# Written-out loop, lanes half a batch apart and a two-pass rounding in the second layer's feed-forward

## The chip, the cores and the metric

The kernel runs on one core of a Trainium2 chip. That core has five engines with instruction queues of their own: TensorE (PE in the profile, its weight loads PEld), VectorE (DVE), ScalarE (ACT), GpSimd (POOL) and SyncE (SP). Each works through its queue in order, and they wait for one another by semaphores. The metric is the device time of one execution of the whole program in microseconds (us), as the median of several runs.

## The reference

The program is a decoder of four layers on x of 8 batches x 256 rows x 128 columns; every sublayer is `x = x + f(layernorm(x))`. The change lies in one of twelve sublayers, the feed-forward of the second layer, in which activations are rounded to 8 bits per row and weights to three values:

```python
def _weight_quant(w):
    scale = 1.0 / jnp.clip(jnp.mean(jnp.abs(w)), 1e-05)
    wq = jnp.clip(jnp.round(w * scale), -1.0, 1.0) / scale
    return w + jax.lax.stop_gradient(wq - w)

def _act_quant(x):
    scale = 127.0 / jnp.clip(jnp.max(jnp.abs(x), axis=-1, keepdims=True), 1e-05)
    xq = jnp.clip(jnp.round(x * scale), -128.0, 127.0) / scale
    return x + jax.lax.stop_gradient(xq - x)

def _bitlinear(x, w):
    return jnp.einsum('bsi,oi->bso', _act_quant(x), _weight_quant(w))
gate = jax.nn.silu(_bitlinear(x, w_gate))
up = _bitlinear(x, w_up)
return _bitlinear(gate * up, w_down)
```

The inner width is 512.

## The kernel before

Each sublayer is a stage with its own tiles and semaphores; between stages all engines meet at a barrier. Names in the profile begin with the stage: `l1f` is this one. A batch of 256 rows is held as two row tiles, t = 0 and t = 1, of 128 rows on the partitions.

The stage first rounds the three weight matrices (lines 2509 to 2521, on VectorE) and then treats the 8 batches in two lanes: lane 0 takes the even batches, lane 1 the odd ones, each with its own tiles, PSUM banks and semaphores. A hardware loop (`Fori`) of four turns treats one batch of each lane per turn. Within a turn the order of every engine's queue is set by `in_turn`: the lane's program for an engine is a generator, and `in_turn` takes one step of lane 0, one of lane 1, then the next of lane 0, and so on. So both lanes do the same step right after one another.

One batch of a lane runs like this, with the lines of the profile:

- VectorE takes the row maxima of the normalised rows `xn` (L2390), makes the scale (L2393) and its reciprocal (L2396), multiplies (L2399, `xr`), clamps (L2403, `xr2`), rounds to bf16 (L2406, `xq`) and makes the scale back (L2408, `back`). Rounding is done by adding and taking off 1.5 * 2^23. I call these the x steps.
- TensorE transposes `xq` (L2340), ScalarE copies it to SBUF (L2371, `xqT`), and TensorE makes the gate and up products of row tile 0 into the banks `gps` and `ups` (L2330).
- ScalarE makes `gate` (L2381, Silu). VectorE multiplies it with the up product (L2420, `h`). Since each lane has one gate bank and one up bank, the products of row tile 1 wait for `h` of row tile 0.
- For each row tile VectorE then has a chain in which every step needs the one before: maximum of `h` (L2425), scale (L2429), reciprocal and product for the way back (L2433, L2434), multiply and clamp above (L2437, `hr`), clamp below and add the rounding constant (L2441), take it off (L2444, `hq`).
- TensorE transposes `hq` in four pieces (L2354), ScalarE copies them (L2377, `hqT`). When both row tiles are there, TensorE makes the down product (L2362, `yps`), and VectorE adds it to x (L2450).
- VectorE also takes the moments of the lane's next batch (L183 to L189, after the x steps), GpSimd raises them to -1/2 (L204), and VectorE normalises the next batch's rows (L195) ahead of L2450.

In ScalarE's queue the copy of row tile 0's `hqT` stands ahead of the gate of row tile 1. The semaphores' wait values depend on the batch, so in the loop they are computed into registers.

## Time and profile before

| what | us |
| --- | --- |
| median of 3 runs | 2320.44 |
| lowest and highest | 2318.49, 2320.83 |
| the profiled execution | 2311.48 |
| its span | 2309.7 |
| this stage, from the weights' first reduction to the last addition | 830.6 to 925.7 |

The profile is of one execution. Its rows give start and duration of instructions from the span's start; the stage is 4% of the span. The stage's loop, from the first row maximum to the last addition to x, runs from 840.9 to 925.7. An instruction row that says x2 has merged two neighbours: its time reaches from the first's start to the last's end. A bracket at the end of a row is the engine's idle time before it and what ended that. VectorE starts an instruction that waits for nothing a little before the one ahead of it has ended, so a merged row is shorter than its parts' sum.

### The profile page before, as it was taken

To read this page: it belongs to the slowest core of one execution; us is meant where nothing else is said; L and a number is where in the kernel's file an instruction comes from. 1 tells how busy PE (TensorE), PEld (TensorE's weight loads), DVE (VectorE), ACT (ScalarE), POOL (GpSimd) and SP (SyncE) were. 2 spreads that over 40 slices of the span, in tenths; PEclk is the share of its full clock that TensorE was granted. 3 is DMA by queue.
4 is the path that set the end of the run, shared out by engine and by line. 5 is a ranking of instruction groups with operands and counts; after the bars stand their busy time and mean duration, and the time that the engine had idled before them with its cause. 6 is when DMAs were issued, how large, how long until landed. Compare 5 with 4: busy or idle time off the path is not lost. (4 is left out here: it accounts for less than half of the span.)

```text
span 2309.7 us, 40574 instructions
## 1 busy us (share of the span) xinstructions
PE 1926.5 (83%) x12996; PEld 1312.7 (57%) x12996; DVE 1491.2 (65%) x3988; ACT 1008.5 (44%) x2613; POOL 954.9 (41%) x1428
## 2 busy tenths in 40 slices
PE   5998569999668943899999897797997999999955
PEld 2554347888566522575666554574664565656544
DVE  5774757777588978667557675875764455554650
ACT  2664445555343322446365456221443545454512
POOL 3550235666341300545445452332664243342534
PEclk8999669999889975899999998898998999999968
DMA  1000611111130000000000000000000000000042
GB/s 41 2 1 33 268 46 16 21 20 20 30 141 1 1 1 0 1 1 0 0 0 1 1 1 1 1 1 2 1 2 6 1 1 0 0 0 0 0 139 79
DMA packets 34647, 50.92 MB, mean 22 GB/s; under 512 B 3289, under 2 KB 29017, under 8 KB 33856
## 3 DMA queue, kind: packets, MB, share of 16 engines
q1 hardware_dynamic: 26352, 40.73, 5.1%
q0 software_dynamic: 8144, 8.27, 2.1%
q8 instruction: 84, 1.38, 0.2%
q14 instruction: 67, 0.55, 0.1%
HBM read 39.00 MB, written 10.06 MB: 21 GB/s over the span
## 5 line engine op out<-in xcount | busy, mean ns | idle before, releaser
L3253 ACT ACTIVATE l3x_lane_p<-l3x_lane_s,l3x_lane_nmax 128x192 f32<-128x192 f32 (+1 forms) x256 | 119.1, 473 | 111.5 <-DVE l3x_lane_nmax L3311 111.5
L3100 POOL TENSOR_TENSOR l3x_lane_pc<-l3x_lane_p,l3x_lane_rec 128x128 f32<-128x128 f32 x128 | 51.3, 401 | 245.5 <-DVE l3x_lane_rec L3318 244.3
L337 POOL TENSOR_TENSOR l2a_lane_p<-l2a_lane_p,l2a_lane_weight 128x512 f32<-128x512 f32 (+1 forms) x128 | 106.0, 828 | 108.1 <-DVE l2a_lane_weight L673 105.0
L573 ACT ACTIVATE l2a_lane_p<-l2a_lane_r,l2a_lane_nmax 128x128 f32<-128x128 f32 (+1 forms) x256 | 106.0, 429 | 43.2 <-DVE l2a_lane_nmax L661 43.2
L435 PE MATMUL l2a_lane_r<-l2a_lane_kbd,l2a_lane_q 128*128 128x256 f32 (+1 forms) x256 | 107.5, 505 | 0.0
L3101 POOL TENSOR_TENSOR l3x_lane_p<-l3x_lane_p,l3x_lane_rec 128x512 f32<-128x512 f32 (+1 forms) x128 | 106.0, 828 | 0.0
L3311 DVE TENSOR_REDUCE l3x_lane_nmax<-l3x_lane_s 128x2 f32<-128x640 f32 (+1 forms) x128 | 87.8, 687 | 24.1 <-PE l3x_lane_s L3164 23.5
L1153 DVE TENSOR_REDUCE l0a_nmax<-l0a_first 128x2 f32<-128x512 f32 x128 | 82.4, 686 | 31.3 <-PE l0a_first L943 29.2
L3160 PE MATMUL l3x_lane_s<-l3x_lane_k,l3x_lane_q 64*128 64x320 f32 (+1 forms) x512 | 89.9, 428 | 10.4 <-ACT l3x_lane_p L3253 8.5
L393 PE MATMUL l2a_lane_r<-l2a_lane_xnT,L_attn_weights 128*128 128x256 f32 x384 | 91.8, 394 | 0.0
L1089 ACT ACTIVATE l0a_pt<-l0a_second 128x512 f32<-128x512 f32 x128 | 69.6, 595 | 46.2 <-PE l0a_second L963 46.1
L943 PE MATMUL l0a_first<-l0a_km,l0a_q 32*128 32x512 f32 x256 | 87.8, 673 | 0.8 <-DVE l0a_nmax L1153 0.8
L661 DVE TENSOR_REDUCE l2a_lane_nmax<-l2a_lane_r 128x2 f32<-128x512 f32 (+1 forms) x128 | 70.7, 555 | 26.5 <-PE l2a_lane_r L439 23.1
L963 PE MATMUL l0a_second<-l0a_qv,l0a_ka 32*128 32x256 f32 x512 | 80.5, 409 | 8.1 <-ACT l0a_pt L1089 8.1
L1153 DVE TENSOR_REDUCE l3a_nmax<-l3a_first 128x2 f32<-128x256 f32 (+1 forms) x128 | 65.5, 553 | 33.3 <-PE l3a_first L955 31.8
L4016 POOL TENSOR_TENSOR l0f_zrstd<-l0f_zveps,l0f_half 128x1 f32<-128x1 f32 x39 | 42.0, 1076 | 101.2 <-DVE l0f_zveps L4480 101.2
L1089 ACT ACTIVATE l3a_pt<-l3a_second 128x384 f32<-128x384 f32 x128 | 55.8, 488 | 62.8 <-PE l3a_second L963 62.8
L393 PEld LDWEIGHTS l2a_lane_r<-l2a_lane_xnT,L_attn_weights 128*128 128x128 f32 x384 | 71.5, 195 | 15.2 <-DVEq L597 5.3
L2626 PE MATMUL l1a_y<-l1a_diag,l1a_state 128*128 128x128 f32 x512 | 66.9, 287 | 13.0 <-DVE l1a_state L2727 13.0
L943 PE MATMUL l3a_first<-l3a_km,l3a_q 32*128 32x256 f32 (+1 forms) x256 | 75.2, 549 | 1.5 <-DVE l3a_nmax L1153 1.1
L4134 PE MATMUL l0f_a<-L_ffn_weights,l0f_turned 128*128 x312 | 75.6, 386 | 0.8 <-ACT l0f_turned L4298 0.8
L898 POOL TENSOR_SCALAR_AFFINE_SELECT l3a_pt<-l3a_pt 128x256 f32<-128x256 f32 x128 | 50.2, 410 | 58.1 <-ACT l3a_pt L1089 58.0
(803 smaller groups left out, 5698.5 us busy)
## 6 DMA issues: line engine op xcount, KB each, us to landing
L_ffn_weights<-L_ffn SPq DMA_DIRECT2D x1, 13435.0 KB, 36.0
l3f_w<-L_ffn_W SPq DMA_DIRECT2D x16, 256.0 KB, 6.2
L_attn_weights<-L_attn SPq DMA_DIRECT2D x1, 2449.0 KB, 10.3
L_xattn_weights<-L_xattn SPq DMA_DIRECT2D x1, 2114.0 KB, 19.4
L_ffn_weights<-L_ffn SPq DMA_DIRECT2D x16, 128.0 KB, 3.7
l0f_rows<-l0f_act SPq DMA_DIRECT2D x1, 1056.0 KB, 5.4
l0f_rowv<-L_ffn SPq DMA_DIRECT2D x1, 1024.0 KB, 4.6
l0f_acc<-sb_x SPq DMA_DIRECT2D x1, 1024.0 KB, 5.2
```

The source lines that it names most:

```text
L337: pool.tensor_tensor(P[:, :, 0:n], P[:, :, 0:n], by[:, i % self.PR, :].unsqueeze(2).to_broadcast([128, 2, n]), ALU.mult).then_inc(self.p_d ...
L393: mm = pe.matmul(R.bank(k)[:, r * S:(r + 1) * S], w(key + "r" * r)[:, c * 128:c * 128 + 128], xnT[:, :], start=True, stop=True)
L435: mm = pe.matmul(so, self.q_sb[:, u * self.nq // self.NP, qt * 128:qt * 128 + 128], self.kbd[:, kh:kh + 2, 0:n], start=True, stop=not self ...
L573: e = act.activation(self.P[m][:, hh, 0:n], R.bank(k)[:, hh * S:hh * S + n], ACT.Exp, bias=self.nmax[:, m, hh:hh + 1], accum_out=self.sums ...
L943: mm = pe.matmul(so, q_sb[n // 2 % 2][32 * t:32 * t + 32, chunk(n % 2), 128 * qt:128 * qt + 128], km[n // 2 % 2][32 * t:32 * t + 32, :, n ...
L963: return pe.matmul(second[i % W][:, c0:c1], ka[m // 2 % 2][32 * t:32 * t + 32, v, m % 2, 128 * kt:128 * kt + 128], qv[m % 2][32 * t:32 * t ...
L1089: act.activation(PT[G % 4][:, t, 0:c1], second[i % W][:, 0:c1], ACT.Exp).then_inc(exped, 1)
L1153: v.tensor_reduce(nmax[n % 2][:, qt, r:r + 17:16], first[i % W][:, :].rearrange("p (v k) -> p v k", v=2)[:, :, 0:k], AX.X, ALU.max, negate ...
L3101: pool.tensor_tensor(P[:, :, 0:nb, 0:128], P[:, :, 0:nb, 0:128], by.unsqueeze(3).to_broadcast([128, 2, nb, 128]), ALU.mult).then_inc(self. ...
L3160: pe.matmul(self.scores[:, j * 512:j * 512 + n], self.q_sb[lo:lo + 64, u, qt * 128:qt * 128 + 128], self.k_sb[lo:lo + 64, u, 0:n], start=T ...
L3253: e = act.activation(self.P[m][:, hh, :, :].rearrange("p t k -> p (t k)")[:, 0:n], self.scores[:, hh * 512:hh * 512 + n], ACT.Exp, bias=se ...
L3311: v.tensor_reduce(self.nmax[:, i % self.PR, :], self.scores[:, :].rearrange("p (j k) -> p j k", j=2)[:, :, 0:n], AX.X, ALU.max, negate=Tru ...
```

## The change

Two things, both in this stage alone.

The rounding on VectorE has one pass fewer. For x, two multiplications, one per row tile with a scalar per row, that also add the rounding constant take the place of the multiplication of the whole batch; the clamp between is gone, and the last pass takes the constant off and clamps above. For `h`, one pass multiplies and adds the constant, and a second takes it off and clamps above; the third is gone. (The lower clamp is left out: a value scaled by its row's largest magnitude lies within -127 to 127.)

The four loops, one for each engine, are written out, so that the queue holds four turns one after the other with constant wait values, and `half_turn_apart` sets the order in place of `in_turn`: lane 0 does `cut` steps of its first batch alone, and from then on the rest of one lane's batch alternates with the first `cut` steps of the other lane's.

```diff
+def half_turn_apart(first, second, cut):
+    first, second = [iter(p) for p in first], [iter(p) for p in second]
+    in_turn(islice(first[0], cut))
+    for i in range(len(first)):
+        in_turn(first[i], islice(second[i], cut))
+        in_turn(islice(first[i + 1], cut) if i + 1 < len(first) else (), second[i])
...
-    XS, HS = 6, 6
+    XS, HS = 5, 5
...
-        v.tensor_tensor(self.xr[:, :, :], nrm.xn[:, :, :], self.ascale[:, :].unsqueeze(2).to_broadcast([128, QT, D]),
-                        ALU.mult).then_inc(xstep, 1)
+        for t in range(QT):
+            r = v.tensor_scalar(self.xr[:, t, :], nrm.xn[:, t, :], self.ascale[:, t:t + 1], ROUND, ALU.mult, ALU.add)
+        r.then_inc(xstep, 1)
         yield
         v.wait_ge(xstep, XS * b + 4)
-        v.tensor_scalar(self.xr2[:, :, :], self.xr[:, :, :], 127.0, -128.0, ALU.min, ALU.max).then_inc(xstep, 1)
-        yield
-        v.wait_ge(xstep, XS * b + 5)
-        v.tensor_scalar(self.xq[:, :, :], self.xr2[:, :, :], ROUND, -ROUND, ALU.add, ALU.add).then_inc(self.xq_done, 1)
+        v.tensor_scalar(self.xq[:, :, :], self.xr[:, :, :], -ROUND, 127.0, ALU.add, ALU.min).then_inc(self.xq_done, 1)
...
-            v.tensor_scalar(hr[:, t, :], h[:, t, :], self.hscale[:, t:t + 1], 127.0, ALU.mult, ALU.min)\
+            v.tensor_scalar(hr[:, t, :], h[:, t, :], self.hscale[:, t:t + 1], ROUND, ALU.mult, ALU.add)\
                 .then_inc(hstep, 1)
             yield
             v.wait_ge(hstep, hs + 5)
-            v.tensor_scalar(hr[:, t, :], hr[:, t, :], -128.0, ROUND, ALU.max, ALU.add).then_inc(hstep, 1)
-            yield
-            v.wait_ge(hstep, hs + 6)
-            v.tensor_scalar(self.hq[:, t, :], hr[:, t, :], -ROUND, None, ALU.add).then_inc(self.hq_done, 1)
+            v.tensor_scalar(self.hq[:, t, :], hr[:, t, :], -ROUND, 127.0, ALU.add, ALU.min).then_inc(self.hq_done, 1)
...
-            with pool.Fori(0, B // LANES) as i:
-                in_turn(*(ln.pool(pool, i) for ln in lanes))
+            half_turn_apart(*([ln.pool(pool, i) for i in range(B // LANES)] for ln in lanes), 1)
```

TensorE's and ScalarE's loops are replaced in the same way with a cut of 4, VectorE's with a cut of 13.

What this does to VectorE's order after row tile 0's `hq` (L2444 before, L2446 after). Before, in the turn of the loop; a row without tiles is register arithmetic:

```order
L2444 TENSOR_SCALAR l1f_lane0_hq<-l1f_lane0_hr 128x512
L2444 TENSOR_SCALAR l1f_lane1_hq<-l1f_lane1_hr 128x512
L2420 SCALAR_TENSOR_TENSOR l1f_lane0_h<-l1f_lane0_ups,l1f_lane0_back,l1f_lane0_gate 128x512
L2420 SCALAR_TENSOR_TENSOR l1f_lane1_h<-l1f_lane1_ups,l1f_lane1_back,l1f_lane1_gate 128x512
L2424 REGISTER_ALU
L2425 TENSOR_REDUCE l1f_lane0_hmax<-l1f_lane0_h 128x1
L2425 TENSOR_REDUCE l1f_lane1_hmax<-l1f_lane1_h 128x1
```

After, in the first batch of lane 0 (line numbers are those of the changed kernel: L2425 is `h`, L2430 its maximum, L2397 the row maximum of x):

```order
L2446 TENSOR_SCALAR l1f_lane0_hq<-l1f_lane0_hr 128x512
L2425 SCALAR_TENSOR_TENSOR l1f_lane0_h<-l1f_lane0_ups,l1f_lane0_back,l1f_lane0_gate 128x512
L2397 TENSOR_REDUCE l1f_lane1_amax<-l1f_lane1_xn 128x2
L2430 TENSOR_REDUCE l1f_lane0_hmax<-l1f_lane0_h 128x1
L2400 TENSOR_SCALAR l1f_lane1_amax<-l1f_lane1_amax 128x2
L2434 TENSOR_SCALAR l1f_lane0_hmax<-l1f_lane0_hmax 128x1
L2403 RECIPROCAL l1f_lane1_ascale<-l1f_lane1_amax 128x2
L2438 RECIPROCAL l1f_lane0_hscale<-l1f_lane0_hmax 128x1
```

Before, lane 1's `hq` stands between lane 0's `hq` and lane 0's next `h`; now lane 0's next `h` follows its own `hq` at once, and the other lane's x steps come behind it.

VectorE again, at row tile 0 of lane 1's first batch, now:

```order
L2452 SCALAR_TENSOR_TENSOR sb_x<-l1f_lane0_yps,l1f_lane0_back,sb_x 128x128 x2
L2425 SCALAR_TENSOR_TENSOR l1f_lane1_h<-l1f_lane1_ups,l1f_lane1_back,l1f_lane1_gate 128x512
L2430 TENSOR_REDUCE l1f_lane1_hmax<-l1f_lane1_h 128x1
L2434 TENSOR_SCALAR l1f_lane1_hmax<-l1f_lane1_hmax 128x1
L2438 RECIPROCAL l1f_lane1_hscale<-l1f_lane1_hmax 128x1
L2439 TENSOR_TENSOR l1f_lane1_back<-l1f_lane1_hmax,l1f_wmean 128x1
L2442 TENSOR_SCALAR l1f_lane1_hr<-l1f_lane1_h,l1f_lane1_hscale 128x512
L2446 TENSOR_SCALAR l1f_lane1_hq<-l1f_lane1_hr 128x512
L2397 TENSOR_REDUCE l1f_lane0_amax<-l1f_lane0_xn 128x2
L2425 SCALAR_TENSOR_TENSOR l1f_lane1_h<-l1f_lane1_ups,l1f_lane1_back,l1f_lane1_gate 128x512
```

The chain from `h` to `hq` of one lane, whose steps alternated with the other lane's in the loop before, now stands alone from `h` to `hq`; one step of the other lane comes before the next `h`.

TensorE around the down product (`yps`). Before:

```order
L2354 MATMUL l1f_lane0_tps<-sb_identb,l1f_lane0_hq 128x128 x4
L2354 MATMUL l1f_lane1_tps<-sb_identb,l1f_lane1_hq 128x128 x4
L2362 MATMUL l1f_lane0_yps<-l1f_wq,l1f_lane0_hqT 128x128 x4
L2360 REGISTER_ALU
L2362 MATMUL l1f_lane0_yps<-l1f_wq,l1f_lane0_hqT 128x128 x4
L2362 MATMUL l1f_lane1_yps<-l1f_wq,l1f_lane1_hqT 128x128 x8
```

After, from lane 0's first batch to the first gate product of its second (L2361 transposes `hq`, L2369 is the down product, L2347 transposes `xq`, L2337 are the gate and up products):

```order
L2361 MATMUL l1f_lane0_tps<-sb_identb,l1f_lane0_hq 128x128 x8
L2369 MATMUL l1f_lane0_yps<-l1f_wq,l1f_lane0_hqT 128x128 x8
L2347 MATMUL l1f_lane1_tps<-sb_identb,l1f_lane1_xq 128x128 x2
L2337 MATMUL l1f_lane1_gps<-l1f_wq,l1f_lane1_xqT 128x512
L2337 MATMUL l1f_lane1_ups<-l1f_wq,l1f_lane1_xqT 128x512
L2337 MATMUL l1f_lane1_gps<-l1f_wq,l1f_lane1_xqT 128x512
L2337 MATMUL l1f_lane1_ups<-l1f_wq,l1f_lane1_xqT 128x512
L2361 MATMUL l1f_lane1_tps<-sb_identb,l1f_lane1_hq 128x128 x8
L2347 MATMUL l1f_lane0_tps<-sb_identb,l1f_lane0_xq 128x128 x2
L2369 MATMUL l1f_lane1_yps<-l1f_wq,l1f_lane1_hqT 128x128 x8
L2337 MATMUL l1f_lane0_gps<-l1f_wq,l1f_lane0_xqT 128x512
```

Before, both lanes' down products follow both lanes' transposes. Now lane 1's `xq` is transposed behind lane 0's down product, while lane 0's `xq` is transposed ahead of lane 1's.

## Rows read from the trace of the kernel before

**Rows 1.** A moment, a turn, busy us: PE, PEld, DVE, ACT, POOL; then PEclk, DMA share, GB/s

```profile
864.60:865.30 0.70, 0.48 (x4) 0.23 (x4) 0.44 (x5) 0.24 (x1) 0.00 (x0) 0.99 0.00 0
862.00:883.30 21.30, 8.05 (x44) 4.26 (x44) 17.50 (x66) 5.47 (x10) 1.39 (x2) 0.58 0.00 0
```

**Rows 2.** Groups of instructions by line, from 840.4 to 928 us: VectorE's

```profile
L2420 DVE SCALAR_TENSOR_TENSOR l1f_lane_h<-l1f_lane_ups,l1f_lane_back,l1f_lane_gate 128x512 f32<-128x512 f32 x16 | 12.0, 751 | 8.9 <-ACT l1f_lane_gate L2381 8.7
...
L2425 DVE TENSOR_REDUCE l1f_lane_hmax<-l1f_lane_h 128x1 f32<-128x512 f32 x16 | 10.2, 676 | 0.0
...
L2437 DVE TENSOR_SCALAR l1f_lane_hr<-l1f_lane_h,l1f_lane_hscale 128x512 f32<-128x512 f32 x16 | 7.0, 478 | 0.0
...
L2441 DVE TENSOR_SCALAR l1f_lane_hr<-l1f_lane_hr 128x512 f32<-128x512 f32 x16 | 6.0, 418 | 0.0
L2444 DVE TENSOR_SCALAR l1f_lane_hq<-l1f_lane_hr 128x512 bf16<-128x512 f32 x16 | 6.0, 417 | 0.0
...
L195 DVE TENSOR_SCALAR l1f_lane_xn<-sb_x,l1f_lane_mv,l1f_lane_rstd 128x128 f32 (+1 forms) x18 | 5.0, 338 | 0.3 <-POOL l1f_lane_rstd L204 0.3
...
L2399 DVE TENSOR_TENSOR l1f_lane_xr<-l1f_lane_xn,l1f_lane_ascale 128x256 f32<-128x256 f32 x8 | 3.0, 422 | 0.0
...
L2433 DVE RECIPROCAL l1f_lane_hscale<-l1f_lane_hmax 128x1 f32<-128x1 f32 x16 | 2.3, 160 | 0.0
...
L2429 DVE TENSOR_SCALAR l1f_lane_hmax<-l1f_lane_hmax 128x1 f32<-128x1 f32 x16 | 2.2, 149 | 0.0
L2434 DVE TENSOR_TENSOR l1f_lane_back<-l1f_lane_hmax,l1f_wmean 128x1 f32<-128x1 f32 x16 | 2.2, 140 | 0.0
...
L2403 DVE TENSOR_SCALAR l1f_lane_xr<-l1f_lane_xr 128x256 f32<-128x256 f32 x8 | 1.9, 285 | 0.0
```

**Rows 3.** Timeline of VectorE, with start, us and idle before, in this stage

```profile
840.88 0.74 DVE L2390 TENSOR_REDUCE l1f_lane_amax<-l1f_lane_xn 128x2 f32<-128x256 f32 x2
...
871.72 0.76 DVE L2444 TENSOR_SCALAR l1f_lane_hq<-l1f_lane_hr 128x512 bf16<-128x512 f32 x2
874.13 0.75 DVE L2420 SCALAR_TENSOR_TENSOR l1f_lane_h<-l1f_lane_ups,l1f_lane_back,l1f_lane_gate 128x512 f32<-128x512 f32 x1 [1.65 <-ACT l1f_lane_gate L2381]
...
881.81 0.61 DVE L2450 SCALAR_TENSOR_TENSOR sb_x<-l1f_lane_yps,l1f_lane_back,sb_x 128x128 f32 x2 [0.83 <-PE l1f_lane_yps L2362]
...
925.13 0.61 DVE L2450 SCALAR_TENSOR_TENSOR sb_x<-l1f_lane_yps,l1f_lane_back,sb_x 128x128 f32 x2 [0.24 <-PE l1f_lane_yps L2362]
```

**Rows 4.** Timeline of VectorE: two passes over the weights that wait for one another

```profile
834.10 0.43 DVE L2519 TENSOR_SCALAR L_ffn_weights<-L_ffn_weights 128x512 f32<-128x512 f32 x1
834.56 0.43 DVE L2521 TENSOR_SCALAR l1f_wq<-L_ffn_weights 128x512 bf16<-128x512 f32 x1
```

**Rows 5.** Timeline of TensorE in this stage

```profile
843.47 0.61 PE L2340 MATMUL l1f_lane_tps<-sb_identb,l1f_lane_xq 128*128 128x128 bf16 x4 [10.41 <-DVE l1f_lane_xq L2406]
844.42 0.60 PE L2330 MATMUL l1f_lane_gps<-l1f_wq,l1f_lane_xqT 128*128 128x512 bf16 x1 [0.34 <-ACT l1f_lane_xqT L2371]
...
859.41 1.93 PE L2362 MATMUL l1f_lane_yps<-l1f_wq,l1f_lane_hqT 128*128 128x128 bf16 x16
...
872.20 0.61 PE L2354 MATMUL l1f_lane_tps<-sb_identb,l1f_lane_hq 128*128 128x128 bf16 x4 [3.14 <-DVE l1f_lane_hq L2444]
```

**Rows 6.** Timeline of ScalarE in this stage

```profile
843.90 0.66 ACT L2371 ACTIVATE l1f_lane_xqT<-l1f_lane_tps 128x256 bf16<-128x256 bf16 x2 [12.06 <-PE l1f_lane_tps L2340]
845.06 0.69 ACT L2381 ACTIVATE l1f_lane_gate<-l1f_lane_gps,l1f_lane_back 128x512 f32<-128x512 f32 x1 [0.50 <-PE l1f_lane_gps L2330]
...
872.85 0.60 ACT L2377 ACTIVATE l1f_lane_hqT<-l1f_lane_tps 128x512 bf16<-128x512 bf16 x1 [5.03 <-PE l1f_lane_tps L2354]
873.34 0.68 ACT L2381 ACTIVATE l1f_lane_gate<-l1f_lane_gps,l1f_lane_back 128x512 f32<-128x512 f32 x1
```

**Rows 7.** The page: engines' instructions (x), and the instruction queue's packets and MB

```profile
PE 1926.5 (83%) x12996; PEld 1312.7 (57%) x12996; DVE 1491.2 (65%) x3988; ACT 1008.5 (44%) x2613; POOL 954.9 (41%) x1428
...
q14 instruction: 67, 0.55, 0.1%
```

More of the change, by code:

```diff
@@ L1 @@
 from contextlib import ExitStack
-from itertools import zip_longest
+from itertools import islice, zip_longest
 import numpy as np
@@ L2300, in __init__ @@
         self.xr = st.sb("xr", [128, QT, D])
-        self.xr2 = st.sb("xr2", [128, QT, D])
         self.xq = st.sb("xq", [128, QT, D], BF16)
@@ L2410, in vector @@
         yield
-        v.wait_ge(xstep, XS * b + 6)
+        v.wait_ge(xstep, XS * b + XS)
         yield
@@ L2496, in _ @@
             pe.wait_ge(wstep, 12)
-            with pe.Fori(0, B // LANES) as i:
-                in_turn(*(ln.tensor(pe, i) for ln in lanes))
+            half_turn_apart(*([ln.tensor(pe, i) for i in range(B // LANES)] for ln in lanes), 4)
         @block.scalar
@@ L2502, in _ @@
             act.preload_act_table(ACT.Silu)
-            with act.Fori(0, B // LANES) as i:
-                in_turn(*(ln.scalar(act, i) for ln in lanes))
+            half_turn_apart(*([ln.scalar(act, i) for i in range(B // LANES)] for ln in lanes), 4)
         @block.vector
@@ L2525, in _ @@
                 ln.nrm.norm_rows(v, 0)
-            with v.Fori(0, B // LANES) as i:
-                in_turn(*(ln.vector(v, i) for ln in lanes))
+            half_turn_apart(*([ln.vector(v, i) for i in range(B // LANES)] for ln in lanes), 13)
     st.close()
```

## The prediction

> **What bounds the kernel now.** Only one stage changes, so I read that stretch alone: first the busy time of one turn of its loop [rows 1], then the groups by line with their idle time [rows 2], then the timelines of the three engines that pass work round [rows 3, 5, 6]. In a turn of 21.30 us VectorE is busy for 17.50, TensorE for 8.05, ScalarE for 5.47 [rows 1]. So VectorE leads, but it also waits: 3.8 us per turn. The largest part stands before `h` (L2420): 8.9 us in four turns, 2.2 per turn [rows 2]. One such wait in detail: lane 0's `hq` of row tile 0 ends at 871.72 + 0.42 = 872.14, its next `h` starts at 874.13, 1.99 later; lane 1's `hq` fills 0.34 of that and 1.65 are idle [rows 3]. The 1.99 are a round trip: 0.06 to the transposes (872.20), 0.65 until the copy starts (872.85), 0.49 until the gate starts (873.34), 0.68 for the gate, 0.11 back to VectorE [rows 5, 6]. The gate of row tile 1 stands behind row tile 0's copy in ScalarE's queue, and the change leaves that so. No other engine's work makes this trip shorter; only VectorE work placed inside it covers it.
>
> So the question is how much of each round trip VectorE has something to put into, and how a lane's own chain runs when the other lane isn't between its steps.
>
> **A pass less.** L2441 goes: 0.418 us long [rows 2]. Two neighbours that don't wait for one another take 0.76 together where one takes 0.42 [rows 3], so each costs 0.34 of VectorE's time. Four per turn: -1.36, over four turns -5.4 us. The x steps come out even: per lane L2399 (0.42 - 0.08) and L2403 (0.285 - 0.08) go, 0.54; two passes like L195 (0.338 - 0.08 each) come, 0.52 [rows 2]. The other passes keep their form; another constant in the same two-scalar pass is taken at nothing.
>
> **A step that waits for its forerunner.** Two passes over the weights, each waiting for the one before, start at 834.10 and 834.56: 0.46 apart for a length of 0.43 [rows 4]. So a waiting step costs its length + 0.035, an independent one its length - 0.08: 0.12 more. In the loop before, nearly every step has the other lane's step between itself and its forerunner and pays nothing. The chain of one lane alone, from the start of `h` to the end of `hq`, is 0.75 + 0.68 + 0.15 + 0.22 (reciprocal, and the product that starts 0.08 into it and lasts 0.14) + 0.48 + 0.42, and five waits of 0.035: **2.88 us** [rows 2, 4]. The Trainium skill says otherwise (VectorE: DVE Perf Modes, section "The DRAIN you can't avoid"): eight copies with a semaphore after each took just as long as with one at the end, so the semaphore is free. The rows here speak against that; by the skill's rule the sum would be some 6 us lower, the second rival below.
>
> **The order.** The stage's critical path now goes alternately through a batch of lane 0 and one of lane 1. Per batch it has four legs.
>
> 1. First chain, `h` to `hq` of row tile 0: 2.88, since the whole chain stands alone. In lane 0's batches from the second on, lane 1's two additions to x come after `h`: 0.61 for both less 0.08 [rows 3], and less the 0.12 of a wait that they fill, +0.41.
> 2. The round trip to `h` of row tile 1: 1.99 as measured. The order shows why it isn't covered: in lane 0's batches `h` follows `hq` at once, and the other lane's x steps are queued behind the waiting `h`; in lane 1's batches one of them, the row maximum, stands ahead.
> 3. Second chain with the other lane's x steps between. These took 843.47 - 840.88 = 2.6 for two lanes [rows 3, 5], 1.3 per lane, and fill about 0.55 of the chain's five waits (0.12 each): 2.88 + 1.33 - 0.55 = 3.66. For lane 1, whose row maximum (0.33) runs inside leg 2, 3.45 (one wait is open again).
> 4. The handover, `hq` of row tile 1 to the other lane's first `h`. From lane 0 to lane 1, in TensorE's order: 0.06 + 0.65 (transposes) + 0.60 (copy) + 0.05 [rows 5, 6], four pieces of the down product at (1.93 - 0.31) / 15 = 0.108, 0.43 [rows 5], then lane 1's `xq` transposes until their copy, 843.90 - 843.47 = 0.43, from there to the gate product 844.42, 0.52, to the gate 845.06, 0.64, the gate 0.69, and 0.11: 4.18. From lane 1 to lane 0 the `xq` transposes stand ahead of the down product and their copy runs beside it, so 0.43 + 0.52 fall out: 3.23. VectorE has the normalisation, the moments (1.4 us together) and an addition to put in here, not enough for either.
>
> A batch of lane 0: 2.88 + 0.41 + 1.99 + 3.66 + 4.18 = 13.12. A batch of lane 1: 2.88 + 1.99 + 3.45 + 3.23 = 11.55. **A turn: 24.67**, against (925.13 + 0.61 - 840.88) / 4 = 21.2 before [rows 3].
>
> Ends: lane 0's first x steps stand alone, 1.33 + 5 x 0.12 = 1.9, and then 0.06 + 0.43 + 0.52 + 0.64 + 0.69 + 0.11: 4.3 to the first `h`. The last batch of lane 1 has no other lane's x steps and no handover: 2.88 + 1.99 + 2.88, then 0.06 + 0.65 + 0.60 + 0.05 + 0.63 (four pieces to their end) + 0.04 + 0.61 for the additions: 10.4.
>
> Sum: 4.3 + 4 x 13.12 - 0.41 (lane 0's first batch has no additions of lane 1) + 3 x 11.55 + 10.4 = **101.4 us** from the first row maximum to the last addition. Before, 925.74 - 840.88 = 84.9. Difference **+16.5 us**. The gain of the shorter rounding is in it; without it the sum would be some 6 higher.
>
> What else moves: GpSimd's powers (two per turn) are asked for right after the moments and are needed a whole chain later; hidden by the same chains, 0.7 us if that cover went. Register arithmetic and the branches go; on VectorE it is inside the 21.2 and absent from the legs. Nothing outside the stage changes, and all engines meet at a barrier behind it.
>
> The profiled execution took 2311.5 (span 2309.7), 9 us under the median of 2320.4; I add the difference to both: profiled 2328.0, **median 2337.0 us**.
>
> **Code that must be fetched.** The queues get three more bodies of about 100 instructions each on VectorE and TensorE. The instruction queue with 67 packets suits VectorE, ScalarE and GpSimd, with 3988 + 2613 + 1428 = 8029 instructions [rows 7], some 120 per packet (which engine it serves is my estimate), so about 3 packets more, and few on TensorE. They took 0.1% of 16 engines' span, 37 us / 67 = 0.55 each. Lower bound 0 (all fetched ahead, as in the written-out stages), upper 3 us (each waited for, and TensorE's as much again). I take 0.
>
> **Rivals.**
>
> *The lanes cover each other (faster).* If VectorE always found work in the round trips, as two lanes out of step are meant to allow, a turn would be VectorE's busy time: 17.50 - 1.36 = 16.1, four times, plus the ends that nothing covers (2.4 us at the start, 2.0 at the end): 69, -16 us, 2304. It holds from the point where the work queued between `hq` and the next `h` exceeds 1.99 us. For it: TensorE and ScalarE have room [rows 1]. Against: the order puts 0 and 0.33 us there. 6%.
>
> *A wait that is met costs nothing.* Then the lone chains save 0.12 per step: 8 first chains, the last second chain and the first x steps with 5 each, 50 x 0.12 = 6 us: +10.5, 2331. Against: rows 4. 9%.
>
> *Only the rounding counts (faster).* If the new order lost on the round trips just what the old one loses, 2.2 per turn, and the handovers were covered, -5.4 and the register arithmetic would remain: -6, 2314. For this the handover would have to shrink to the 1.4 us of work that stands in it. 5%. A share of losses that cancels this to within 0.2%: 2%.
>
> *TensorE's clock.* The granted clock of the turn is 0.58, so nearly all at the lower level of 1.2 GHz [rows 1]; four transposes took 0.61 at 872.20 [rows 5] and 0.48 in a moment granted 0.99 [rows 1]. Were it 2.4 GHz throughout, each 0.43 and each 0.64 on the path would lose about half: 1.0 in a handover, 0.3 in a round trip, some 10 us in all, +6.5, 2327. TensorE gets less dense work, which speaks against it. 5%.
>
> *Fetching is waited for, or legs are longer by what I don't see* (a wait for two semaphores at each `h`): +3 to +7, 2340 to 2344. 9%.
>
> **How the numbers follow.** The forecast, both waits open on each lane, gets 64%; its own range is 16.5 +- 4 (0.25 us on each of 16 legs that are summed from pieces), 2333 to 2341. The clock rival and the free waits reach to 2327, fetching to 2344. So 2327 to 2344 holds about 85%; only the faster cases lie outside. A difference of 0.2% (4.6 us) is about what a measurement can tell. Faster 6 + 5 = 11%, the same 2%, slower 64 + 9 + 5 + 9 = 87%.
>
> **What the changed profile would show.** Right: the stage some 16 us longer; VectorE's idle time before `h` near 2 us at row tile 1 in lane 0's batches and 1.7 in lane 1's, also 1.5 to 2 before each first `h`, all ended by the gate; steps of the lone chain 0.035 apart; passes of the kind L2441 gone and the other passes as long as now; lane 1's `xq` transposed behind `yps` with a wait of several us. Wrong: idle times before `h` under 1 us, a granted clock near 1 in the stage, a pause before TensorE or VectorE that no semaphore ends, or another stage that moved by more than 1 us.

## The result, and the profile after

Median 2341.22 us (4 runs, 2337.67 to 2343.11) against 2320.64 in the same comparison: ratio **1.0094, 95% interval 1.0076 to 1.0112**. The kernel got slower by 0.9%. A repeat of the unchanged comparison, below, gives 1.0065 (1.0040 to 1.0090). The profiled execution took 2337.67, its span 2335.9. Other numbers of loops and legs below are each from one profiled execution of a kernel.

One turn and the whole loop of the stage in the changed kernel, busy us of PE, PEld, DVE, ACT, POOL, then PEclk, DMA share and GB/s (answers to [rows 1]):

```profile
877.96:902.42 24.46, 8.48 (x43) 3.95 (x44) 16.24 (x60) 5.58 (x10) 1.41 (x2) 0.50 0.01 1
...
849.74:950.19 100.45, 34.84 (x173) 15.63 (x176) 65.97 (x241) 22.43 (x40) 5.62 (x8) 0.50 0.00 0
```

The same view of the kernel before, over its loop:

```profile
840.88:925.74 84.86, 32.56 (x176) 17.20 (x176) 69.65 (x257) 21.88 (x40) 5.56 (x8) 0.52 0.00 0
```

The loop went from 84.86 to 100.45: +15.59. VectorE's busy time fell by 3.68, its idle time rose by 19.27. VectorE's groups after say where (busy, mean ns of one, then idle before; answers to [rows 2]):

```profile
L2425 DVE SCALAR_TENSOR_TENSOR l1f_lane_h<-l1f_lane_ups,l1f_lane_back,l1f_lane_gate 128x512 f32<-128x512 f32 x16 | 12.0, 750 | 27.9 <-ACT l1f_lane_gate L2388 27.9
L2430 DVE TENSOR_REDUCE l1f_lane_hmax<-l1f_lane_h 128x1 f32<-128x512 f32 x16 | 10.9, 681 | 0.2
L2442 DVE TENSOR_SCALAR l1f_lane_hr<-l1f_lane_h,l1f_lane_hscale 128x512 f32<-128x512 f32 x16 | 7.7, 484 | 0.3
L2446 DVE TENSOR_SCALAR l1f_lane_hq<-l1f_lane_hr 128x512 bf16<-128x512 f32 x16 | 6.8, 426 | 0.6
...
L2452 DVE SCALAR_TENSOR_TENSOR sb_x<-l1f_lane_yps,l1f_lane_back,sb_x 128x128 f32<-128x128 f32 x16 | 4.8, 344 | 3.8 <-PE l1f_lane_yps L2369 3.8
...
L2407 DVE TENSOR_SCALAR l1f_lane_xr<-l1f_lane_xn,l1f_lane_ascale 128x128 f32<-128x128 f32 x16 | 3.8, 282 | 0.0
```

Of the 19.3 us of new idle time 19.0 stand before `h`: 8.9 us in the kernel before (8.7 of it ended by the gate, [rows 2]), 27.9 in the changed one. The passes themselves last what they did (750, 681, 484, 426 against 751, 676, 478, 417), and the group like L2441 is gone. The timeline of VectorE (answers to [rows 3]):

```profile
853.86 0.75 DVE L2425 SCALAR_TENSOR_TENSOR l1f_lane_h<-l1f_lane_ups,l1f_lane_back,l1f_lane_gate 128x512 f32<-128x512 f32 x1 [1.34 <-ACT l1f_lane_gate L2388]
854.65 0.69 DVE L2430 TENSOR_REDUCE l1f_lane_hmax<-l1f_lane_h 128x1 f32<-128x512 f32 x1
855.37 0.15 DVE L2434 TENSOR_SCALAR l1f_lane_hmax<-l1f_lane_hmax 128x1 f32<-128x1 f32 x1
...
856.33 0.43 DVE L2446 TENSOR_SCALAR l1f_lane_hq<-l1f_lane_hr 128x512 bf16<-128x512 f32 x1
858.74 0.75 DVE L2425 SCALAR_TENSOR_TENSOR l1f_lane_h<-l1f_lane_ups,l1f_lane_back,l1f_lane_gate 128x512 f32<-128x512 f32 x1 [1.98 <-ACT l1f_lane_gate L2388]
...
861.83 0.42 DVE L2446 TENSOR_SCALAR l1f_lane_hq<-l1f_lane_hr 128x512 bf16<-128x512 f32 x1
...
866.40 0.75 DVE L2425 SCALAR_TENSOR_TENSOR l1f_lane_h<-l1f_lane_ups,l1f_lane_back,l1f_lane_gate 128x512 f32<-128x512 f32 x1 [1.54 <-ACT l1f_lane_gate L2388]
...
868.87 0.43 DVE L2446 TENSOR_SCALAR l1f_lane_hq<-l1f_lane_hr 128x512 bf16<-128x512 f32 x1
869.21 0.41 DVE L2397 TENSOR_REDUCE l1f_lane_amax<-l1f_lane_xn 128x2 f32<-128x256 f32 x1
871.28 0.75 DVE L2425 SCALAR_TENSOR_TENSOR l1f_lane_h<-l1f_lane_ups,l1f_lane_back,l1f_lane_gate 128x512 f32<-128x512 f32 x1 [1.66 <-ACT l1f_lane_gate L2388]
...
874.25 0.43 DVE L2446 TENSOR_SCALAR l1f_lane_hq<-l1f_lane_hr 128x512 bf16<-128x512 f32 x1
...
877.96 0.75 DVE L2425 SCALAR_TENSOR_TENSOR l1f_lane_h<-l1f_lane_ups,l1f_lane_back,l1f_lane_gate 128x512 f32<-128x512 f32 x1 [1.85 <-ACT l1f_lane_gate L2388]
...
880.81 0.43 DVE L2446 TENSOR_SCALAR l1f_lane_hq<-l1f_lane_hr 128x512 bf16<-128x512 f32 x1
```

There are now four waits for the gate in a turn where there were two (16 in the loop against 8): lane 0's row tile 1 (1.98, covered by nothing), the handover to lane 1 (1.54), lane 1's row tile 1 (1.66, a row maximum of 0.41 stands in the trip) and the handover to lane 0 (1.85). The steps of the lone chain follow one another with gaps: 854.65 + 0.69 = 855.34, the next starts at 855.37.

TensorE and ScalarE at the handover from lane 0 to lane 1 and, from 874.73, back (answers to [rows 5, 6]):

```profile
862.31 0.61 PE L2361 MATMUL l1f_lane_tps<-sb_identb,l1f_lane_hq 128*128 128x128 bf16 x4 [4.88 <-DVE l1f_lane_hq L2446]
...
863.60 0.61 PE L2369 MATMUL l1f_lane_yps<-l1f_wq,l1f_lane_hqT 128*128 128x128 bf16 x4 [0.26 <-ACT l1f_lane_hqT L2384]
864.01 0.42 PE L2347 MATMUL l1f_lane_tps<-sb_identb,l1f_lane_xq 128*128 128x128 bf16 x2
864.90 0.61 PE L2337 MATMUL l1f_lane_gps<-l1f_wq,l1f_lane_xqT 128*128 128x512 bf16 x1 [0.48 <-ACT l1f_lane_xqT L2378]
...
874.73 0.61 PE L2361 MATMUL l1f_lane_tps<-sb_identb,l1f_lane_hq 128*128 128x128 bf16 x4 [4.77 <-DVE l1f_lane_hq L2446]
875.13 0.42 PE L2347 MATMUL l1f_lane_tps<-sb_identb,l1f_lane_xq 128*128 128x128 bf16 x2
875.35 1.29 PE L2369 MATMUL l1f_lane_yps<-l1f_wq,l1f_lane_hqT 128*128 128x128 bf16 x8
```

```profile
857.46 0.60 ACT L2384 ACTIVATE l1f_lane_hqT<-l1f_lane_tps 128x512 bf16<-128x512 bf16 x1 [3.71 <-PE l1f_lane_tps L2361]
857.96 0.68 ACT L2388 ACTIVATE l1f_lane_gate<-l1f_lane_gps,l1f_lane_back 128x512 f32<-128x512 f32 x1
```

Lane 1's `xq` has been ready for TensorE since lane 0's second chain, but its transposes wait until 864.01 behind the down product, and the gate product needs their copy. On ScalarE the gate at 857.96 starts right behind the copy, as before.

The page (answers to [rows 7]): VectorE has 16 instructions fewer, and the instruction queue has one packet more.

```profile
PE 1939.3 (83%) x12993; PEld 1315.1 (56%) x12996; DVE 1486.2 (64%) x3972; ACT 1009.1 (43%) x2613; POOL 953.2 (41%) x1428
...
q14 instruction: 68, 0.56, 0.1%
```

### The profile page after: what moved, and what is told of

It is laid out like the page before. It is cut to its first block and busy times, and to the rows that moved or that the text cites. A ratio compares the mean times of both kernels' runs of the same rounds, so it can differ in the third digit from the quotient of the medians.

```text
span 2335.9 us, 40382 instructions
## 1 busy us (share of the span) xinstructions
PE 1939.3 (83%) x12993; PEld 1315.1 (56%) x12996; DVE 1486.2 (64%) x3972; ACT 1009.1 (43%) x2613; POOL 953.2 (41%) x1428
## 5 line engine op out<-in xcount | busy, mean ns | idle before, releaser
L3158 PE MATMUL l3x_lane_s<-l3x_lane_k,l3x_lane_q 64*128 64x320 f32 (+1 forms) x512 | 89.9, 428 | 10.4 <-ACT l3x_lane_p L3251 8.5
L943 PE MATMUL l0a_first<-l0a_km,l0a_q 32*128 32x512 f32 x256 | 93.2, 727 | 0.8 <-DVE l0a_nmax L1153 0.8
L963 PE MATMUL l0a_second<-l0a_qv,l0a_ka 32*128 32x256 f32 x512 | 86.0, 429 | 6.4 <-ACT l0a_pt L1089 6.4
L393 PEld LDWEIGHTS l2a_lane_r<-l2a_lane_xnT,L_attn_weights 128*128 128x128 f32 x384 | 71.1, 194 | 15.9 <-DVEq L597 6.3
```

Of the source, the lines that this page charges most:

```text
L393: mm = pe.matmul(R.bank(k)[:, r * S:(r + 1) * S], w(key + "r" * r)[:, c * 128:c * 128 + 128], xnT[:, :], start=True, stop=True)
L943: mm = pe.matmul(so, q_sb[n // 2 % 2][32 * t:32 * t + 32, chunk(n % 2), 128 * qt:128 * qt + 128], km[n // 2 % 2][32 * t:32 * t + 32, :, n ...
L963: return pe.matmul(second[i % W][:, c0:c1], ka[m // 2 % 2][32 * t:32 * t + 32, v, m % 2, 128 * kt:128 * kt + 128], qv[m % 2][32 * t:32 * t ...
L3158: pe.matmul(self.scores[:, j * 512:j * 512 + n], self.q_sb[lo:lo + 64, u, qt * 128:qt * 128 + 128], self.k_sb[lo:lo + 64, u, 0:n], start=T ...
```

## The experiments

**The same comparison again.** The changed kernel, unchanged.

> The changed kernel once more, unchanged, against the kernel before. The profile after has the stage's loop (first row maximum to last addition) at 100.4 us against 84.9, +15.6, but the medians differ by 20.6. Theory A: the change costs its stage alone, and the rest is the first stage, which took 10.3 us longer in the profile after because TensorE was granted 0.54 instead of 0.95 from 50 to 80 us, in some executions and not in others: then stage 100.4, all other stages within 1 us of the profile before except the first one, and medians that differ by 15 to 17 us. Theory B: the change also costs 4 to 5 us outside its stage (code or clock): then the medians differ by 20 us again and later stages are longer.

Measured: 2337.05 us, ratio 1.0065 (1.0040 to 1.0090), loop 100.44. The loop is the same to 0.01 us, while the ratio is lower than the first time. The stage alone explains the repeat (112.4 against 96.5 us with its preparation: 1.0069), and not all of the first one. Theory A had its medians right (15.5 us apart) but not all of its stages: four stages behind the changed one differ from the first profile by more than 1 us in this profile too; they are taken up at the end of the next section.

**The shorter rounding alone**, in the loop of before. The passes over `h` are shown; those over x are changed as in the changed kernel.

```diff
-            v.tensor_scalar(hr[:, t, :], h[:, t, :], self.hscale[:, t:t + 1], 127.0, ALU.mult, ALU.min)\
+            v.tensor_scalar(hr[:, t, :], h[:, t, :], self.hscale[:, t:t + 1], ROUND, ALU.mult, ALU.add)\
...
-            v.tensor_scalar(hr[:, t, :], hr[:, t, :], -128.0, ROUND, ALU.max, ALU.add).then_inc(hstep, 1)
-            yield
-            v.wait_ge(hstep, hs + 6)
-            v.tensor_scalar(self.hq[:, t, :], hr[:, t, :], -ROUND, None, ALU.add).then_inc(self.hq_done, 1)
+            v.tensor_scalar(self.hq[:, t, :], hr[:, t, :], -ROUND, 127.0, ALU.add, ALU.min).then_inc(self.hq_done, 1)
```

> The kernel before with the shorter rounding alone; the loop and the lanes in step are kept. Theory (VectorE is the bound between the waits): four passes of 0.34 us fewer per turn, the stage's loop 84.9 - 5.6 = 79.3 us, time 5 to 6 us under before. Rival (the waits for the gate set the pace, and VectorE's passes are hidden in them): stage 84.9, time as before.

Measured: 2313.36 us, ratio 0.9962 (0.9945 to 0.9979), loop 78.39. The rounding is a gain of 6.5 us by itself, 0.9 more than I expected; the median lies 8.2 us under before, where I expected 5 to 6, with an interval that reaches from 5 to 13.

**Everything of the change but the half batch**: written out, short rounding, lanes in step.

```diff
-    first, second = [iter(p) for p in first], [iter(p) for p in second]
-    in_turn(islice(first[0], cut))
     for i in range(len(first)):
-        in_turn(first[i], islice(second[i], cut))
-        in_turn(islice(first[i + 1], cut) if i + 1 < len(first) else (), second[i])
+        in_turn(first[i], second[i])
```

> The changed kernel with its loops written out, but the lanes in step again (step by step in turn) instead of half a batch apart. Theory (the order costs, not the writing out): stage 78.3 us, that is the loop version's 79.3 less about 1 us of register arithmetic; time 6 to 7 us under before and 22 us under the changed kernel. Rival (written-out code has to be fetched and is waited for): the stage is longer than with the loop, by up to the whole 15.6 us if this is the cause, and there are pauses that no semaphore ends.

Measured: 2313.91 us, ratio 0.9969 (0.9950 to 0.9987), loop 76.59. Against the run before, which keeps the loop, writing out saves 1.8 us (I expected about 1); the loop got shorter and not longer, so code that is waited for is no part of the loss. Against the changed kernel (100.45), which differs only in `half_turn_apart`, the half batch costs **23.9 us**. VectorE's waits in the loop (us in total, times, longest), first here:

```profile
DVE l1f_lane_h L2422 <- ACT l1f_lane_gate L2385: 9.1, 9, 1.6
DVE sb_x L2449 <- PE l1f_lane_yps L2366: 3.5, 8, 0.6
```

and in the changed kernel:

```profile
DVE l1f_lane_h L2425 <- ACT l1f_lane_gate L2388: 27.9, 16, 2.0
DVE sb_x L2452 <- PE l1f_lane_yps L2369: 3.8, 5, 1.5
```

18.8 of the 23.9 us are the wait for the gate; 3.8 are busy time (65.97 against 62.14 us), which I put down to the overlap of neighbouring steps that the lone chains lose.

**The half batch with the old rounding.**

```diff
-            half_turn_apart(*([ln.vector(v, i) for i in range(B // LANES)] for ln in lanes), 13)
+            half_turn_apart(*([ln.vector(v, i) for i in range(B // LANES)] for ln in lanes), 15)
```

The three rounding passes of the kernel before come back with it.

> The changed kernel with the long rounding of before, so only the order and the writing out are changed (VectorE's cut is 15, for two more steps up to the same point). Theory (lone chains and round trips): every pass lies on the critical path, so the stage is 6 to 7 us longer than the changed kernel's: 107 us, time 21 to 23 us over before. Rival (the shorter rounding itself does harm in the changed kernel, for example by slower passes): stage below 100 us.

Measured: 2341.44 us, ratio 1.0092 (1.0061 to 1.0124), loop 108.29 (expected: 107; the median is 19.9 us over before, expected 21 to 23). The long rounding costs 7.8 us here and 6.5 in step: nine of the sixteen chains (the eight first ones and the last) stand alone, where a pass should pay the 0.12 of a waiting step as well, 1.1 us; 0.3 are left over.

**The gate ahead of the copy**, on ScalarE in the changed kernel.

```diff
-            if t > 0:
-                act.wait_ge(self.hT_filled, QT * b + t)
-                act.activation(self.hqT[:, t - 1, :, :], self.tps[:, 0:F].rearrange("p (c q) -> p c q", c=FC), ACT.Copy).then_inc(self.hT_done, 1)
             if t < QT:
                 act.wait_ge(self.g_filled, QT * b + t + 1)
                 act.activation(self.gate[:, t, :], self.gps[:, :], ACT.Silu, scale=self.back[:, t, 0:1])\
                     .then_inc(self.gate_done, 1)
+            if t > 0:
+                act.wait_ge(self.hT_filled, QT * b + t)
+                act.activation(self.hqT[:, t - 1, :, :], self.tps[:, 0:F].rearrange("p (c q) -> p c q", c=FC), ACT.Copy).then_inc(self.hT_done, 1)
```

> One edit to the changed kernel: ScalarE takes row tile 1's gate (Silu) before it copies row tile 0's transposed hidden values, where it now copies first. In the changed kernel ScalarE's copy waits for hq of row tile 0 to be rounded and transposed, and the gate that VectorE needs for row tile 1 stands queued behind it: VectorE stands 1.98 us in every batch between its last rounding of row tile 0 and the product of row tile 1. My theory (the order in ScalarE's queue makes this wait): it vanishes, 8 x 1.97 = 15.8 us, the stage's loop goes from 100.4 to about 84.7 us and the time from 2341 to about 2325 us (ratio to the kernel before 1.00, not 1.009). Rival (the gate is late for another reason, its product or its bank, so the order in the queue is no cause): the wait before the product of row tile 1 stays near 1.98 us, the loop at 100 us, the ratio at 1.008 to 1.009. A mixed result, in which the wait moves to the handover between the lanes: loop 90 to 96 us.

Measured: 2323.69 us, ratio 1.0014 (0.9996 to 1.0032), loop 84.86. ScalarE's timeline there, and under it VectorE's two rows at the end of lane 0's first chain:

```profile
857.68 0.69 ACT L2384 ACTIVATE l1f_lane_gate<-l1f_lane_gps,l1f_lane_back 128x512 f32<-128x512 f32 x1 [1.56 <-PE l1f_lane_gps L2337]
859.82 0.60 ACT L2388 ACTIVATE l1f_lane_hqT<-l1f_lane_tps 128x512 bf16<-128x512 bf16 x1 [1.46 <-PE l1f_lane_tps L2361]
```

```profile
858.70 0.43 DVE L2446 TENSOR_SCALAR l1f_lane_hq<-l1f_lane_hr 128x512 bf16<-128x512 f32 x1
859.04 0.74 DVE L2425 SCALAR_TENSOR_TENSOR l1f_lane_h<-l1f_lane_ups,l1f_lane_back,l1f_lane_gate 128x512 f32<-128x512 f32 x1
```

The gate is done at 858.37, before `hq` has ended, and the next `h` starts with no idle time at all. Leg 2 of the prediction is this one order in ScalarE's queue: the loop is 15.6 us shorter in eight batches, and 14.8 of these are idle time before `h`, from 27.9 to 13.1. The first wait and the seven handovers are untouched: 1.34 + 4 x 1.54 + 3 x 1.85 = 13.1.

```profile
DVE l1f_lane_h L2425 <- ACT l1f_lane_gate L2384: 13.1, 8, 1.9
```

**One step earlier across the handover**, on TensorE and ScalarE.

```diff
-            half_turn_apart(*([ln.tensor(pe, i) for i in range(B // LANES)] for ln in lanes), 4)
+            half_turn_apart(*([ln.tensor(pe, i) for i in range(B // LANES)] for ln in lanes), 3)
...
-            half_turn_apart(*([ln.scalar(act, i) for i in range(B // LANES)] for ln in lanes), 4)
+            half_turn_apart(*([ln.scalar(act, i) for i in range(B // LANES)] for ln in lanes), 3)
```

> One edit to the changed kernel: TensorE and ScalarE switch lanes one step earlier in a half batch (3 steps in place of 4), so that the other lane's transposes of x and their copy stand ahead of this lane's down product; VectorE's cut stays. In the changed kernel the first product h of a lane comes 4.15 us (lane 0 to lane 1) and 3.28 us (lane 1 to lane 0) after the last hq of the other. My theory (the handover is long because x is transposed, copied and multiplied only after the down product of the other lane): about 1.05 us less at each of the 7 handovers, loop about 93.1 us, time about 2334 us (ratio about 1.006). Rival (the handover is bound by VectorE's own x steps, so TensorE's order is nothing to it): loop unchanged within 1 us of 100.4, ratio 1.008 to 1.009. In neither case does it reach the kernel before's 84.9 us.

Measured: 2332.27 us, ratio 1.0053 (1.0034 to 1.0073), loop 92.88. The first `h` of a lane after a handover:

```profile
867.22 0.75 DVE L2425 SCALAR_TENSOR_TENSOR l1f_lane_h<-l1f_lane_ups,l1f_lane_back,l1f_lane_gate 128x512 f32<-128x512 f32 x1 [0.67 <-ACT l1f_lane_gate L2388]
...
877.47 0.75 DVE L2425 SCALAR_TENSOR_TENSOR l1f_lane_h<-l1f_lane_ups,l1f_lane_back,l1f_lane_gate 128x512 f32<-128x512 f32 x1 [0.55 <-ACT l1f_lane_gate L2388]
```

1.54 and 1.85 have become 0.67 and 0.55, so the handovers of 4.15 and 3.28 now take 3.29 and 1.98: 7.4 of the 7.6 us that the loop is shorter; one round trip, 1.77 in place of 1.98 idle, makes up the rest. The handovers got shorter and did not go away. From lane 1 to lane 0 the transposes of x already stood ahead of the down product in the changed kernel; there the edit also puts the gate and up products ahead of it.

**The gate ahead of the copy in the kernel before** (the same edit, in the loop).

> One edit to the kernel before (loop, lanes in step, rounding in three passes): ScalarE takes row tile 1's gate before the copy of row tile 0's transposed hidden values, as in the run on the changed kernel. There the other lane's steps cover most of the round trip, so my theory expects a small gain: loop about 79.8 us, from 84.9, time about 2316 us (ratio 0.998). Rival (lanes in step cover the round trip wholly): loop stays at 84.9 us within 0.5, ratio 1.000.

Measured: 2315.69 us, ratio 0.9985 (0.9973 to 0.9998), loop 79.87. Here it is worth 5.0 us, a third of what it is worth in the changed kernel. VectorE's wait for the gate goes from 8.7 to 3.9 us, there it went from 27.9 to 13.1. Lanes in step cover much of the round trip, but not all of it. (The two kernels differ in the rounding and the loop as well; lanes in step with the short rounding wait 9.1 us for the gate, in the kernel written out.)

**In step, with both lanes' gates ahead.** The lanes in step and the short rounding, with the two lanes' gates of row tile 1 ahead of both copies, and both lanes' gate and up products of row tile 1 ahead of the transposes of `hq`:

```diff
+                yield
...
-            if t > 0:
-                act.wait_ge(self.hT_filled, QT * b + t)
-                act.activation(self.hqT[:, t - 1, :, :], self.tps[:, 0:F].rearrange("p (c q) -> p c q", c=FC), ACT.Copy).then_inc(self.hT_done, 1)
...
+            if 0 < t < QT:
+                yield
+            if t > 0:
+                act.wait_ge(self.hT_filled, QT * b + t)
+                act.activation(self.hqT[:, t - 1, :, :], self.tps[:, 0:F].rearrange("p (c q) -> p c q", c=FC), ACT.Copy).then_inc(self.hT_done, 1)
```

The first `yield` stands on TensorE, behind the products of row tile 1.

> The written-out order with the lanes in step and the short rounding (loop 76.6 us, ratio 0.997) with the gates of both lanes' row tile 1 ahead of both copies of transposed hidden values on ScalarE, and on TensorE both lanes' gate and up products of row tile 1 ahead of the transposes of hq. My theory (what is left between the two row tiles in step is the same queue order): loop 67.5 to 69 us, time about 2304 us (ratio 0.993). Rival (VectorE's own steps are by now the bound, or the wait moves to the start of the next batch): loop 74 to 76.6 us, ratio 0.996 to 0.997.

Measured: **2304.17 us, ratio 0.9934 (0.9911 to 0.9957)**, loop 66.90. This beats both kernels; the loop is 0.6 us under my range. The loop by the view of the first rows, and what is left of VectorE's waits in it:

```profile
845.19:912.09 66.90, 30.69 (x173) 15.81 (x176) 61.27 (x241) 22.31 (x40) 5.56 (x8) 0.60 0.00 1
```

```profile
DVE sb_x L2452 <- PE l1f_lane_yps L2367: 3.5, 8, 0.6
DVE l1f_lane_h L2425 <- ACT l1f_lane_gate L2382: 0.3, 1, 0.3
```

VectorE is busy for 61.27 of 66.90 us. The wait for the gate is down to 0.3.

**Half a batch apart, with every remedy**: the same two edits, and cuts of 3, 3 and 12 steps on TensorE, ScalarE and VectorE.

> The half-batch order of the changed kernel with every remedy that the runs before point to: row tile 1's gate ahead of the copy on ScalarE, as a step of its own; on TensorE the gate and up products of row tile 1 as a step ahead of the transposes of hq; cuts of 3, 3 and 12 steps on TensorE, ScalarE and VectorE. The lanes in step with the same remedies had a loop of 66.9 us. My theory (half a batch apart makes VectorE meet lone chains and handovers in which nothing of the other lane is ready, whatever the queues' order): loop 74 to 76 us, time about 2311 us (ratio 0.996 to 0.997), so better than the kernel before but worse than in step. Rival (half a batch apart is a good order that only needed the queues set right for it): loop 66.9 us or less, ratio 0.993 or less.

Measured: 2310.28 us, ratio 0.9935 (0.9913 to 0.9958), loop 73.41.

```profile
852.88:926.29 73.41, 33.58 (x173) 16.11 (x176) 64.32 (x241) 23.18 (x40) 5.97 (x8) 0.55 0.00 1
```

```profile
DVE l1f_lane_h L2428 <- ACT l1f_lane_gate L2385: 4.7, 8, 1.3
DVE sb_x L2455 <- PE l1f_lane_yps L2370: 1.5, 1, 1.5
```

The loop came out 0.6 us below my range, and the measured ratio is lower than I expected; by time alone this kernel and the one in step can't be told apart. By the loops they can: 73.41 against 66.90. Of the 6.5 us VectorE's busy time is 3.0 (64.32 against 61.27), by the same reading the lost overlap, and idle time the rest. So the half batch isn't wrong for a dependency it creates but for what it leaves uncovered; put right, and with the short rounding, it beats the kernel before, and by the loop the old order put right in the same way beats it. Only this one set of cuts was run; that another set closes the gap isn't excluded.

**The kernel before, profiled again.**

> The kernel before, unchanged, profiled once more. The first stage took 214 to 215 us in three of the profiled executions so far and 224 to 226 us in five, whatever the change in the second layer, with one at 218. My theory: its length depends on when the chip grants TensorE the higher clock in that execution, not on the kernel; this execution shows either 214 to 218 or 224 to 226 us, and the loop of the changed stage 84.9 us within 0.3. Rival (the kernel's code, which lies elsewhere in memory in each version, sets the first stage): 214.3 us again, the granted clock of 50 to 80 us again 0.95, and the span again 2309.7 us within 2.

Measured: 2318.21 us, span 2316.5, loop 85.00, first stage 216.6 us. Of a single kernel, then, the first stage took 214.3 in one execution and 216.6 in another, with 0.95 and 0.76 granted from 50 to 80 us. The rival (fixed by the kernel's code) is out as it was stated. A weaker form of it isn't out by this run: the long form of 224 to 226 us (six of the ten profiles taken before this run, not five) hasn't been seen in a profile of the kernel before itself, and both profiles of the changed kernel have it. The medians speak against this form. The rounding alone and the gate in the kernel before were profiled with first stages of 226.0 and 225.8 us; if that were the kernel's own, their ratios would be 1.002 and 1.003 by the profiles (1.001 and 1.002 against the 216.6 of this run), where 0.9962 and 0.9985 were measured, with intervals that end at 0.9979 and 0.9998.

The stage with its preparation (from its first instruction on any engine to the next stage's first), what the ratio would be if nothing else moved, and what was measured:

| kernel | stage, us | by the stage | measured ratio, 95% interval |
| --- | --- | --- | --- |
| before | 96.54, 96.69 | 1 | |
| changed | 112.45 | 1.0069 | 1.0094 (1.0076 to 1.0112) |
| changed, again | 112.42 | 1.0068 | 1.0065 (1.0040 to 1.0090) |
| rounding alone | 90.07 | 0.9972 | 0.9962 (0.9945 to 0.9979) |
| in step, written out | 88.58 | 0.9966 | 0.9969 (0.9950 to 0.9987) |
| half batch, old rounding | 120.28 | 1.0102 | 1.0092 (1.0061 to 1.0124) |
| gate ahead | 96.85 | 1.0001 | 1.0014 (0.9996 to 1.0032) |
| cuts 3 | 104.87 | 1.0036 | 1.0053 (1.0034 to 1.0073) |
| gate ahead, kernel before | 91.56 | 0.9979 | 0.9985 (0.9973 to 0.9998) |
| in step, gates ahead | 78.90 | 0.9924 | 0.9934 (0.9911 to 0.9957) |
| half batch, all remedies | 85.41 | 0.9952 | 0.9935 (0.9913 to 0.9958) |

Nine of the ten intervals hold the ratio that the stage alone gives. The one that doesn't is the first comparison, four executions on each side.

## Why the prediction was right, step by step

The forecast was 2337.0, with a range of 2327 to 2344; the measured 2341.22 is inside, just above the 2333 to 2341 that the leading case had for itself. That the repeat's median, 2337.05, falls on the forecast is luck: its six executions lie between 2330.8 and 2343.3. What the prediction is to be judged by are the legs.

| leg | predicted | measured | from the timeline of VectorE |
| --- | --- | --- | --- |
| first chain, lane 1 | 2.88 | 2.90 | 866.40 to 868.87 + 0.43 |
| first chain, lane 0, with lane 1's additions | 3.29 | 3.28 | 877.96 to 880.81 + 0.43 |
| round trip | 1.99 | 1.98 | 856.76 to 858.74, and 869.30 to 871.28 |
| second chain, lane 0 | 3.66 | 3.51 | 858.74 to 861.83 + 0.42 |
| second chain, lane 1 | 3.45 | 3.40 | 871.28 to 874.25 + 0.43 |
| handover, lane 0 to 1 | 4.18 | 4.15 | 862.25 to 866.40 |
| handover, lane 1 to 0 | 3.23 | 3.28 | 874.68 to 877.96 |
| to the first `h` | 4.3 | 4.12 | 849.74 to 853.86 |
| a turn | 24.67 | 24.46 | 877.96 to 902.42 |
| last batch of lane 1, to the end | 10.4 | 10.38 | 939.81 to 950.19 |
| the loop | 101.4 | 100.45 | 849.74 to 950.19 |

- **The order** was right in mechanism and in size: no leg is off by more than 0.18 us, and all waits before `h` were ended by the gate. The gate run took away the round trips and left the handovers as they were; the cut run shortened the handovers and left all round trips but one (0.2 us). So these causes are shown and not only argued.
- **The round trip** was taken from the kernel before and stayed what it was. The central step of the prediction, that the order of the queue (and not the load of an engine) decides whether it is covered, is what the comparison with the lanes in step shows: 9.1 us of waits for the gate against 27.9. But the prediction also says that only VectorE work placed inside the trip can cover it and that no other engine's work makes it shorter. That holds only while ScalarE's order stays as it is: with the gate ahead of the copy no trip is left to cover.
- **A pass less** was sized too small. I took the two new x passes to be like L195 (0.338 each); they last 0.282 (L2407 above), so 0.12 per lane and turn less, 0.96 in all. With 5.4 for the pass of `h` and 0.1 from x this makes 6.5, the 6.47 that the rounding alone gave. The same 0.12 is most of the 0.15 that lane 0's second chain was predicted too long, and more than the 0.05 of lane 1's. L195 takes two scalars per row; L2437 [rows 2] had the right form, one scalar per row and a constant, and I passed it over for its length.
- **A step that waits for its forerunner**: predicted 0.035 behind its end. In the lone chain the ends and starts are 854.61 to 854.65, 855.34 to 855.37, 855.52 to 855.56: 0.03 to 0.04. The first chain of lane 1 is the bare chain of seven steps, and 2.90 against 2.88 leaves no room for waits that cost nothing. The busy time agrees: the rival's 50 waiting steps lose an overlap of 0.08 each, 4 us, and against the lanes in step 3.8 were measured. By the rule of the Trainium skill (VectorE: DVE Perf Modes, section "The DRAIN you can't avoid") that a semaphore after each step costs nothing extra, the loop would have been some 6 us shorter. The trace disagrees: a step that waits starts 0.03 after its forerunner has ended, one that doesn't 0.08 before. The section compares a semaphore after each of eight copies with one after the last; whether its copies waited for one another it doesn't say.
- **Code that must be fetched**: 0, within 0 to 3. One packet more on the queue of [rows 7], where the prediction had about 3, one more on the other instruction queue (85 against 84), and no pause before VectorE or TensorE in the stage that the waits don't explain. Writing out gains 1.8 us: 0.95 is busy time of VectorE (63.09 against 62.14), and of the idle time four waits of 0.3 before the moments, 1.1 in all, are absent in the kernels without the loop, while other waits change by a few tenths.
- **Rivals.** The lanes never covered each other (turn 24.46, not 16.1). TensorE's granted clock was 0.50 over the loop, its lower level of 1.2 GHz, against 0.52 before.
- **The offset from one execution to the median** is the step that failed, though it hardly shows in the figure. I took the 9 us between the profiled execution of before and its median as fixed and forecast 2328.0 for the profiled execution of after; it took 2337.67. The stage makes -0.6 of the difference and the first stage of the program, which the change doesn't touch, +10.3 (214.26 against 224.56 us). The offset was no property of the kernel but of that one execution. Medians came out at +20.6 and, in the repeat, +15.5 us; the stage gives +15.9. The predicted median lies 4.2 us under the first. The 4.7 us by which the first comparison exceeds the stage have no cause that a run shows; they didn't come again.
- **Another stage moved by more than 1 us**, which I had named as a sign of being wrong. Besides the first, the first layer's feed-forward did (-1.3, and anywhere between 360 and 365 us over the twelve profiles), and four later stages: +2.3 us (105.6 to 108.0), -1.3, +1.5 and -1.6, together +0.9. The stage of the 105.6, the third layer's cross-attention, stands at 107.9 to 108.0 in all five profiles of kernels that have both the half batch and the short rounding, and at 105.6 to 105.9 in the other seven. The one behind it (-1.3) splits the same profiles in the same way. No run here tells why; it stays open.

## What to carry to other kernels

Before two lanes are moved apart, list what each engine's queue holds between the end of a lane's chain and its next start: lanes in step cover each other's round trips by the order itself, and moved apart each needs something of its own to put there. Where the wait is for an engine that is mostly idle, look at that engine's order first; here one Silu moved ahead of one copy was worth 15.6 us half a batch apart, more than twice the 6.5 of the shorter rounding, and 5.0 in step. Compare a profile with a profile stage by stage, and don't carry the distance of one execution from the median over to another kernel.
